# Layer 1 of a two-layer recurrent kernel, reordered: keys, queries and values by turns, and the residual added by DMA

### What is the reference?

```python
def _layernorm(x, axis=-1, eps=1e-05): ...   # (x - mean) / sqrt(var + eps)
...
# L1_attn(x, W_qkv, W_out), EPS = 1e-09, HD = 16
def phi(x):
    return jax.nn.elu(x) + 1.0
q, k, v = jnp.split(x @ W_qkv.T, 3, axis=-1)
q = phi(q)
k = phi(k)
kv_cumsum = jnp.cumsum(k * v, axis=2)      # over the tokens of a batch row
k_cumsum = jnp.cumsum(k, axis=2)
out = q * kv_cumsum / (q * k_cumsum + EPS)
return out @ W_out.T * HD ** (-0.5)
...
# L1_ffn(x, W0, bias0, W1, bias1)
D = jax.nn.gelu(x @ W0.T + bias0, approximate=False)   # 256 -> 1024
E = D @ W1.T + bias1                                    # 1024 -> 256
...
x = x + L0_attn(xn) * silu(L0_ffn(xn))    # layer 0, xn = _layernorm(x)
x = x + L1_attn(xn) * silu(L1_ffn(xn))    # layer 1, xn = _layernorm(x)
return x                                   # (2, 1024, 256) float32
```

### Which lines change?

- The body for each tile is written out for all four tiles, where before the middle two were a hardware loop.
- TensorE: keys of both channel blocks, then queries of both, two hidden groups, values of both, four hidden groups, the output projection of the tile before, two hidden groups, both transposes of the next tile's norm, the feed-forward's output. Keys and values share a bank per block, queries and the transposes another.
- ScalarE: silu of the tile before comes first, then one block of exponentials and logarithms, then all Gelu; three table loads per tile for five. Epsilon is the bias of the logarithm.
- VectorE: the Newton product (denominator plus epsilon, times the approximate reciprocal) is one instruction here. Scans start from the last column of the sum before, or from zero where a batch row begins; the multiplied carries are gone.
- GpSimd: the epsilon add and the Newton product leave it. The residual add of tiles 0 to 2 leaves it as well: x is written to the output at the start of layer 1, and the gated product y is added there by an accumulating DMA in two halves.
- The last tile: both channel blocks go through one path, in halves of 256 tokens that span both blocks, with the logarithm and exponential in place of VectorE's reciprocal.

The diff is cut to its core; of VectorE's and GpSimd's programs the new order stands without the lines that it replaces.

```diff
+        kb = [k.score_b, bank(ctx, nc, "l1k")]
+        qb = [k.turn_b, bank(ctx, nc, "l1q")]
...
+        ln.banks = qb
...
+        def nth(c, i):
+            return c * KD + i + 1
+        def part(t, c, i):
+            return t[:, :, i * CH // 2:(i + 1) * CH // 2] if c == LAST else t[:, i]
...
-                with sp.Fori(0, NCH - 1) as c:
-                    sp.wait_ge(x2_done, c + 1)
-                    sp.dma_start(out[bass.ds(c * CH, CH), :].rearrange("(t p) d -> p t d", p=P),
-                                 k.x[:, bass.ds(c * (TPC * D), TPC * D)].rearrange("p (t d) -> p t d", d=D)).then_inc(stored, 16)
+                for c in range(LAST):
+                    sp.dma_start(out[c * CH:(c + 1) * CH, :].rearrange("(t p) d -> p t d", p=P),
+                                 k.x[:, c * (TPC * D):(c + 1) * (TPC * D)].rearrange("p (t d) -> p t d", d=D)).then_inc(x_out[c], 16)
...
+                def keys_queries(c):
+                    if c:
+                        e.wait_ge(ln.lo, nth(c, 1))
+                    for f in range(KD):
+                        if c:
+                            e.wait_ge(kv_done, nth(c - 1, f))
+                        if c or f:
+                            qkv_product(e, k, c, f, 1, kb[f], "k_made")
+                    for f in range(KD):
+                        if c or f:
+                            qkv_product(e, k, c, f, 0, qb[f], "q_made")
+                def values(c):
+                    for f in range(KD):
+                        e.wait_ge(kphi_done, nth(c, f))
+                        qkv_product(e, k, c, f, 2, kb[f], "v_made")
...
-                def body(c, is_first, is_last):
-                    qkv(c, 0, is_first)
-                    for m in range(2, HALF):
-                        hidden(c, m, is_first)
-                    qkv(c, 1, is_first)
-                    if not is_first:
-                        attention_out(c - 1, False)
-                    if not is_last:
-                        norm(c + 1, 0)
-                    for m in range(HALF + 2, NM1):
-                        hidden(c, m, is_first)
-                    ffn_out(c, range(TPC // 2), is_first)
-                    if not is_last:
-                        norm(c + 1, 1)
-                    ffn_out(c, range(TPC // 2, TPC), is_first)
...
+                    for kd in range(KD):
+                        e.wait_ge(qphi_done, nth(c - 1, kd))
+                        ln.transpose(e, c, kd)
                 for n in range(7, 10):
                     e.wait_ge(k.w_lo[n], 16)
-                run(e, body)
-                attention_out(NCH - 1, True)
+                for c in range(NCH):
+                    keys_queries(c)
+                    hidden(c, 0)
+                    hidden(c, 1)
+                    values(c)
+                    for m in range(2, 6):
+                        hidden(c, m)
+                    if c:
+                        attention_out(c - 1)
+                    for m in range(6, NM1):
+                        hidden(c, m)
+                    if c < LAST:
+                        norm(c + 1)
+                    ffn_out(c)
+                attention_out(LAST)
...
+                def reciprocals(c):
+                    for i in range(KD):
+                        s.wait_ge(dq_done, nth(c, i))
+                        nc.scalar.activation(part(lg, c, i), part(dq, c, i), ACT.Ln, bias=eps1[:, 0:1]).then_inc(ln_done, 1)
+                    for i in range(KD):
+                        s.wait_ge(ln_done, nth(c, i))
+                        nc.scalar.activation(part(rec, c, i), part(lg, c, i), ACT.Exp, scale=-1.0).then_inc(rec_done, 1)
...
-                        nc.scalar.preload_act_table_set("natural_log_exp_and_others")
-                    exponentials(c, 0)
-                    if not is_first:
-                        reciprocal(c - 1, 1)
-                    nc.scalar.preload_act_table_set("gelu_and_others")
-                    gelu(c, range(2))
-                    if not is_first:
-                        quotient_hi(c - 1, 1)
-                    gelu(c, range(2, HALF))
-                    if not is_first:
+                    s.wait_ge(e16_done, nth(c, h))
+                    nc.scalar.activation(g16[:, 2 * h:2 * h + 2, :], e16[:, 2 * h:2 * h + 2, :], ACT.Silu).then_inc(silu_out, 1)
+                s.wait_ge(b0_in, 16)
+                s.wait_ge(eps_set, 1)
+                for c in range(NCH):
+                    if c:
                         nc.scalar.preload_act_table_set("silu_and_others")
                         for h in range(TPC // 2):
                             silu(c - 1, h)
-                    nc.scalar.preload_act_table_set("natural_log_exp_and_others")
-                    reciprocal(c, 0)
-                    exponentials(c, 1)
+                        nc.scalar.preload_act_table_set("natural_log_exp_and_others")
+                    exp_keys(c, 0)
+                    exp_keys(c, 1)
+                    if c:
+                        reciprocals(c - 1)
+                    exp_queries(c, 0)
+                    exp_queries(c, 1)
                     nc.scalar.preload_act_table_set("gelu_and_others")
-                    gelu(c, range(HALF, HALF + 2))
-                    if not is_last:
-                        ln.split_hi(s, c + 1, 0)
-                    gelu(c, range(HALF + 2, NM1))
-                    if not is_first:
-                        s.wait_ge(s_done, c * TPC)
-                    quotient_hi(c, 0)
-                    if not is_last:
-                        ln.split_hi(s, c + 1, 1)
-                s.wait_ge(b0_in, 16)
-                s.wait_ge(sem("one_set"), 2)
-                run(s, body)
+                    for m in range(NM1):
+                        gelu(c, m)
+                        if c and m in (1, 2):
+                            quotient_hi(c - 1, m - 1)
+                    if c < LAST:
+                        for kd in range(KD):
+                            ln.split_hi(s, c + 1, kd)
+                nc.scalar.preload_act_table_set("natural_log_exp_and_others")
+                reciprocals(LAST)
                 nc.scalar.preload_act_table_set("silu_and_others")
                 for h in range(TPC // 2):
-                    s.wait_ge(last_step, last_count(LQUOT, h))
-                    nc.scalar.activation(oT[:, HI, 1, half(h)], num[:, 1, half(h)], ACT.Copy).then_inc(o_hi, 1)
-                    silu(NCH - 1, h)
+                    quotient_hi(LAST, h)
+                    silu(LAST, h)
...
+                def features(c):
+                    for f in range(KD):
+                        v.wait_ge(ek_exp, nth(c, f))
+                        nc.vector.tensor_scalar(ek[:, f], ek[:, f], 1.0, 1.0, ALU.min, ALU.subtract).then_inc(ek_cut, 1)
+                    for f in range(KD):
+                        v.wait_ge(ek_cut, nth(c, f))
+                        nc.vector.scalar_tensor_tensor(kphi[:, f], ek[:, f], 1.0, kb[f][:, :], ALU.add, ALU.max).then_inc(kphi_done, 1)
+                    if c < LAST:
+                        v.wait_ge(ln.stats, (c + 2) * TPC)
+                        ln.aggregate(c + 1)
+                    for f in range(KD):
+                        v.wait_ge(eq_exp, nth(c, f))
+                        nc.vector.tensor_scalar(eq[:, f], eq[:, f], 1.0, 1.0, ALU.min, ALU.subtract).then_inc(eq_cut, 1)
+                    for f in range(KD):
+                        v.wait_ge(eq_cut, nth(c, f))
+                        nc.vector.scalar_tensor_tensor(qphi[:, f], eq[:, f], 1.0, qb[f][:, :], ALU.add, ALU.max).then_inc(qphi_done, 1)
...
+                def key_sums(c, f):
+                    if c:
+                        v.wait_ge(dq_done, nth(c - 1, f))
+                        v.wait_ge(kc_done, nth(c - 1, f))
+                    initial = kc[:, f, CH - 1:CH] if c % (T // CH) else 0.0
+                    nc.vector.tensor_tensor_scan(kc[:, f], ones[:, :], kphi[:, f], initial, ALU.mult, ALU.add).then_inc(kc_done, 1)
...
+                def excess(c, i):
+                    v.wait_ge(rec_done, nth(c, i))
+                    nc.vector.scalar_tensor_tensor(part(off, c, i), part(dq, c, i), ATT1_EPS, part(rec, c, i), ALU.add, ALU.mult).then_inc(off_done, 1)
...
+                v.wait_ge(set_, 1)
+                for c in range(NCH):
+                    if c < LAST:
                         ln.statistics(c + 1)
+                    features(c)
+                    if c:
+                        excess(c - 1, 0)
+                        quotient(c - 1, 0)
+                    key_values(c, 0)
+                    key_values(c, 1)
+                    if c:
+                        excess(c - 1, 1)
                         quotient(c - 1, 1)
+                    key_sums(c, 0)
+                    key_sums(c, 1)
+                    if c < LAST:
                         ln.normalise(v, c + 1)
+                    if c == LAST:
+                        value_sums(c, 0)
```

(148 more changed lines are left out.)

205 lines of the change are left out of this document (46 added, 159 removed).

### What does the profiler show before the change?

How to read it: one execution, slowest core, us unless ns; L and a number is a source line. 1 busy time by engine, 2 the same in 40 slices (tenths; PEclk the granted TensorE clock), 3 DMA queues, 4 the chain that set the end, 5 groups by cost and what they waited for, 6 DMA issues and landing times. The chain is left out here.

```text
span 655.7 us, 13709 instructions
## 1 busy us (share of the span) xinstructions
PE 595.5 (91%) x4416; PEld 403.5 (62%) x4416; DVE 511.6 (78%) x991; ACT 438.1 (67%) x1577; POOL 425.9 (65%) x407
## 2 busy tenths in 40 slices
PE   8898988769999999999999999999999888888894
PEld 3464554446777777677677677776777635454553
DVE  6746454577888888988988888888888678888787
ACT  3646545567777777778777777777777355848481
POOL 3031001788888888888888888888887143656552
PEclk9998989999999999999999999999999999999998
DMA  9977435011001001001001001001000000010001
GB/s 295 235 127 81 48 33 64 3 24 25 9 17 24 8 16 24 8 16 24 8 16 24 8 16 24 8 16 24 0 16 17 1 9 1 0 33 0 32 1 64
DMA packets 27130, 23.00 MB, mean 35 GB/s; under 512 B 16352, under 2 KB 21984, under 8 KB 26976
## 3 DMA queue, kind: packets, MB, share of 16 engines
q0 software_dynamic: 2880, 8.39, 9.1%
q1 hardware_dynamic: 24224, 14.27, 8.5%
HBM read 22.92 MB, written 2.10 MB: 38 GB/s over the span
## 5 line engine op out<-in xcount | busy, mean ns | idle before, releaser
L1011 POOL TENSOR_TENSOR pr<-pr,rden 128x512 f32<-128x512 f32 x64 | 66.6, 1041 | 50.9 <-DVE rden L919 50.9
L817 ACT ACTIVATE sq<-proj 128x128 bf16<-128x128 f32 x256 | 67.4, 278 | 45.2 <-PE proj L661 45.2
L676 PE MATMUL outb<-wo,cT 128*128 128x256 f16 x768 | 94.4, 273 | 2.3 <-DVE cT L883 2.3
L661 PE MATMUL proj<-wq,xnT 128*128 128x512 f16 x384 | 93.3, 379 | 1.8 <-PEq L288 1.8
L830 ACT ACTIVATE pr<-score_k,nmax 128x128 f32<-128x128 f32 x256 | 91.8, 392 | 3.0 <-DVE nmax L893 3.0
L676 PEld LDWEIGHTS outb<-wo,cT 128*128 128x128 f16 x768 | 74.0, 98 | 23.2 <-DVE cT L883 8.2
L1000 POOL TENSOR_TENSOR m<-m,l1xn 128x512 f32<-128x512 f32 x64 | 81.4, 1272 | 1.8 <-DVE l1xn L872 1.8
L1003 POOL TENSOR_TENSOR m<-m,ss 128x512 f32<-128x512 f32 x64 | 66.6, 1041 | 5.0
L810 ACT ACTIVATE qT<-turn_q 128x512 f16<-128x512 f32 x64 | 38.2, 597 | 42.9 <-PE turn_q L732 42.9
L1001 POOL TENSOR_TENSOR ss<-ss,mhalf 128x4 f32<-128x4 f32 x64 | 65.3, 1020 | 0.0
L830 ACT ACTIVATION_READ_ACCUMULATOR pr<-score_k,nmax 128x1 f32 x256 | 59.5, 232 | 0.0
(11 more groups left out here) (168 smaller groups left out, 1405.1 us busy)
## 6 DMA issues: line engine op xcount, KB each, us to landing
vwin<-vown SPq DMA_DIRECT2D x32, 128.0 KB, 2.2
x_sb<-in_x SPq DMA_DIRECT2D x4, 512.0 KB, 7.7
wq<-in_wq POOLq DMA_DIRECT2D x4, 512.0 KB, 8.8
wo<-in_wo POOLq DMA_DIRECT2D x4, 512.0 KB, 12.3
wf<-in_wf POOLq DMA_DIRECT2D x4, 512.0 KB, 9.2
kT<-kT SPq DMA_DIRECT2D x14, 128.0 KB, 2.7
x<-x_sb SPq DMA_DIRECT2D x3, 512.0 KB, 2.9
gu_raw<-in_wgu SPq DMA_DIRECT2D x2, 512.0 KB, 5.7
```

Source lines behind the costliest of these rows:

```text
L661: mm = e.matmul(bk[:, :], k.xnT[:, xs, kd, tokens(u)], w[:, ws, kd, cols], start=(kd == 0 and i == 0), stop=(kd == KD - 1 and i == 2))
L676: mm = e.matmul(out_b[u.b][:, 0:D], cT[:, cs, h].rearrange("p w q -> p (w q)"), k.wo[:, ws, u.g * G + h, :], start=(u.g == 0 and h == 0 an ...
L817: r = nc.scalar.activation(sq[:, u.par, h], bk[:, h * DH:(h + 1) * DH], ACT.Square, accum_out=ss[:, u.g, h:h + 1])
L1011: nc.gpsimd.tensor_tensor(pr[:, u.g], pr[:, u.g], rden[:, u.g].unsqueeze(2).broadcast_to([P, 4, P]), ALU.mult).then_inc(normed, 1)
```

### How fast was the old version?

| | |
|---|---|
| median of 3 runs | 656.33 us (655.77 to 660.77) |
| the profiled execution | 657.86 us, span 655.7 us |
| TensorE clock granted | 0.991 of full on the mean |
| PE busy | 595.5 us (91%) |
| DVE busy | 511.6 us (78%) |
| ACT busy | 438.1 us (67%) |
| POOL busy | 425.9 us (65%) |
| layer 1, tiles 1, 2, 3 start (first keys on PE) | 552.05, 583.21, 614.28 us |
| busy in 545 to 655.7 us, DVE scans for keys / for key-values | 10.6 / 10.1 us, 6 each |

### Faster or slower?

The kernel now needs 1.0% less time.

The changed kernel took 651.37 us (median of 7 runs, 649.67 to 652.15) against 656.91 us of the kernel before on the same chip: ratio 0.9899, interval 0.9877 to 0.9921. Measured again in another series it took 650.31 us against 656.69 us, ratio 0.9923 (0.9899 to 0.9947). By the two ratios the kernel is about 0.9% faster, 6.6 and 5.1 us; the medians alone lie 5.5 and 6.4 us apart.

What follows compares the result with a forecast made beforehand. The prediction took TensorE to bound the kernel in layer 1. Gains of 5.4 us (three tile periods), 4.2 us (tail) and 0.5 us (tile 0) summed to 10.1 us, giving 646.2 us, range 640.5 to 652.5.

Steps and rivals of the forecast that it cites:

- TensorE bounds layer 1, and a tile takes 29.3 us for 31.07: Layer 1's period per tile of 512 tokens, set by TensorE: about 29.3 us, 1.8 less than before.
- The forecast wait of 1.5 to 2 us for the Gelu behind the quotient: In each tile, one TensorE wait of 1.5 to 2 us for ScalarE's Gelu, which stands behind the quotient.
- 27.8 us of work: TensorE's tile of 31.07 us less waits of 0.94, 1.30 and 1.02 us: nearly all matmul work, only reordered.
- the Newton product on VectorE at about 0.68 us: Per tile, VectorE takes over two Newton products from GpSimd, of about 0.68 us.
- three periods of 1.8 us: Layer 1's tile periods: three, each 1.8 us shorter, give 5.4 us of the forecast gain.
- The tail: Last tile's start to the last output projection: 28 to 29 us instead of 32.9, about 4.2 us less.
- Tile 0: First tile of layer 1: a gain of perhaps 0.5 us.
- The strongest way to the other side: VectorE's in-order program sets a 33 us period; the kernel ends near 662 us. Chance of any slower result: 0.07.

### Why the prediction came out right in direction and range, and too high in gain

**What makes the change faster.** A shorter chain through ScalarE, VectorE and GpSimd ahead of TensorE's work. Its largest shown part are the two table loads that ScalarE is spared in each tile: put back in tiles 1 to 3, at one place of the changed order, they brought the kernel from 650.31 to 654.73 us, and a tile at the full clock from 29.2 to 31.0 us. The next is the relief of GpSimd: with the epsilon add and the Newton product back there a tile at the full clock took 30.7 us, and the kernel 653.43 us for 650.3 to 651.4. The two were put back one at a time and do not add up: 1.8 and 1.5 us are together more than the 1.95 us that the second tile gained, which fits a chain where each is worth its full price only while the other is saved too; both together were not put back. The new order of TensorE's program, the order of ScalarE's within its block and the new path of the last tile were not put back, and their own share stays open. From the residual by accumulating DMA no gain is to be seen: with GpSimd's add put back the kernel took 651.80 us.

**TensorE bounds layer 1, and a tile takes 29.3 us for 31.07: right at the full clock, with some luck.** The second tile took 29.21 us. The forecast wait of 1.5 to 2 us for the Gelu behind the quotient is there at 2.06 us. With ScalarE's copy of the quotient two Gelu later and the output projection behind all hidden groups, it fell to 0.24 us. The forecast took the low end, 1.5 us, on 27.8 us of work. The wait was 0.6 us longer, and TensorE was busy for only 27.16 us of the tile, as the 27.8 still held a wait of 0.37 us for VectorE's gated product that is gone too. The two errors cancelled. The prediction also had the Newton product on VectorE at about 0.68 us, read off the quotient's row; it took 0.93 us on the mean.

**The slow clock behind that wait: missed, 3.3 us.** The prediction priced the wait and not what follows it, though in the last tile before the change 12 matmuls behind a wait of 4.34 us took 2.54 us, at a granted clock of 0.50, for 1.48 at the full clock. In the profile of the changed kernel the clock granted to TensorE went from 1.00 to 0.50 (2.4 to 1.2 GHz) behind the wait in the third and the fourth tile, and 24 matmuls took 4.45 us for 2.79, 1.66 us each time. With eight matmuls of no use in the idle time the projection took 2.8 us in all tiles, and those tiles were 1.66 and 1.65 us shorter. Timed, that kernel took 649.13 us; its interval overlaps the changed kernel's, so the traces and not the times settle this. In the three profiles with waits shortened to at most 1.4 us ahead of the projection, this one among them, the clock fell there in none of 9 tiles; in the four profiles with the wait of 2.05 to 2.13 us it fell in 6 of 12.

**The sum counted one tile twice: 1.8 us.** It took three periods of 1.8 us, and then the tail from the start of the last tile on, which holds the third of those periods. Only two tiles lie between the start of the second tile and that of the last. With its own terms the prediction should have said 2 x 1.8 + 4.2 + 0.5 = 8.3 us. That the sum was not further off is luck: what was counted twice is nearly what tile 0 gained beyond its term (below).

**The tail: gained 1.5 us where 4.2 was forecast.** From the start of the last tile to its output projection the kernel took 31.37 us for 32.88; 28 to 29 was the count. 1.66 us of the miss is the slow clock: with the idle time filled this stretch took 29.72 us, a gain of 3.2 us. The remaining 1 us hangs on the order at the end of the last tile. There the last two hidden groups stand behind the output projection of the tile before; the last chain, from the denominators to the quotient, begins on ScalarE only when their Gelu is done, with a table load of 1.28 us. With the second copy of the quotient two Gelu later and that projection behind all hidden groups, the stretch took 28.89 us, inside the count. Which of the two moves did it was not tested.

**Tile 0: gained 2.1 us where 0.5 was forecast.** The kernel before waited 2.84 us there for a Gelu, which stood behind a logarithm that had waited 3.20 us for GpSimd's denominator, and behind a table load. The changed one takes that logarithm in the next tile and waits 0.89 us for the normalisation. This row stood in the trace before, and the prediction shows no reading of it. In the profiles of three of the edited kernels, whose first tile has the same work, 1.6 us of it was lost again to the clock, behind a wait of about 1.8 us at the start of layer 1.

**The balance.** 10.1 forecast, less 1.8 counted twice, less 3.3 for the clock, less 1.0 at the end of the last tile, plus 1.6 in tile 0, makes 5.6 us; the trace shows 5.67 in layer 1.

**The strongest way to the other side**, a period of 33 us set by VectorE's program, did not come, but it was near. When TensorE's Gelu wait was taken away by moving the copy and the projection, 1.5 us of waiting for VectorE's normalisation stood in its place and the tile stayed at 29.2 us.

### What carries over to other kernels?

When two engines take turns inside a tile, price an idle gap of TensorE twice: the gap itself, and the half clock that may follow it; here that was 2.06 us and then 1.66 us in two tiles of three. Cut a tile's time at events that each stand in one term only, so that a period is not counted in the tail again. A table load or a product costs what its place in the chain makes of it: 2.56 us of table loads cost 1.8 us per tile, and the residual add, put back on GpSimd at up to 3.25 us a tile, cost nothing that the times show.

### What did the runs show of the hardware?

- The clock fell behind some waits of about 2 us and not behind others of the same length, and not by the tile. Ahead of the projection, after waits of 2.05 to 2.13 us, it fell in two tiles of three in both profiles of the changed kernel, and in one of three with the residual on GpSimd and with two more table loads. With waits of 0.2 to 0.3 us there it did not fall. At the start of layer 1, after 1.76 to 1.77 us, it fell in three profiles of the new order and stayed up in four. Nor is the length of the one wait enough to tell: it stayed up behind 2.84 us in tile 0 of the kernel before, and fell behind 2.48 us in tile 0 with epsilon and the Newton product on GpSimd. Each fall cost 1.6 to 1.7 us in these stretches. What decides it within a kernel stays open.
- Some of VectorE's operations take longer when GpSimd works beside them. In the changed kernel two operations of one input each on the queries' exponentials took 1.91 us while GpSimd multiplied; with the exponentials 2.7 us later, GpSimd being done, each took 0.43 us. Scans for the keys took 1.20 to 1.28 us or 2.11 us each and nothing between; their mean of 1.7 us is of these two. The rows of the changed kernel:

```profile
582.81 2.67 POOL L1406 TENSOR_TENSOR num<-num,rec 128x512 f32<-128x512 f32 x2 [10.48 <-ACT rec L1213]
583.85 1.91 DVE L1277 TENSOR_SCALAR eq<-eq 128x512 f32<-128x512 f32 x2 [0.92 <-ACT eq L1203]
```

  This is also why two table loads of 2.56 us cost only 1.8 us: counted from the tile's start VectorE began these operations 2.7 us later with them, and ended them 1.8 us later. The Trainium skill, "VectorE: DVE Perf Modes", section "Two Vector instructions with no wait between them", calls VectorE's second read interface to SBUF shared with GpSimd, and lists two SBUF inputs, or one input in a two-port mode, as what reads through it. The trace agrees for two inputs: two scans took 4.21 us for 3.25 where GpSimd did more. One-input operations took longer as well, 4.80 us for 3.20; whether they ran in a two-port mode no run shows. An operation with one of its two inputs in PSUM, qphi<-eq,turn_q, took 0.67 us beside a GpSimd product in the kernel with the Newton product on GpSimd, and 0.68 us without.
